# Thirteen row tiles transposed by TensorE instead of by the DMA

## The edit

Tiles 36 to 48 (`BY_PE` = 36) are transposed by TensorE in iterations 34 to 46, right after the keys of iteration i: eight float16 transposes of 128 by 128 into bank 6, seen as float16. ScalarE copies the bank into `xT` after the two activations on the keys. Bank 6 is also the bank of the whole tiles' sums. In iterations 33, 38 and 41 `add_units` now follows the iteration's steps, and in 38 and 41 it waits for ScalarE's copy; `keep_ah` and `degrees` now follow the units' halves on ScalarE and VectorE. Tiles 0 to 35 are transposed by the DMA as before.

```diff
+BY_PE = 36
+        turn_bank = bank[6][:, :].bitcast(F16)
+            def turn_tile(t):
+
+                pe.wait_ge(s["hi_made"], t + 1)
+                pe.wait_ge(s["lo_made"], t + 1)
+                if t > BY_PE:
+                    pe.wait_ge(turned[(t - 1) % 3], 16 * ((t - 1) // 3) + 16)
+                after(pe, s["ah_made"], sum(1 for i in TILES_K if i < t - 2))
+                for c in range(2 * C):
+                    r = nc.tensor.transpose(turn_bank[:, c * P:(c + 1) * P], natural(t)[:, c * P:(c + 1) * P], ident16[:])
+                r.then_inc(s["steps_turned"], 1)
...
-                if i in TILES_K:
-                    add_units(TILES_K[i])
+                if BY_PE <= i + 2 < T:
+                    turn_tile(i + 2)
                 for m in PLAN.get(("k", i), ()):
                     add_step(m)
+                if i in TILES_K:
+                    if BY_PE <= i + 2:
+                        pe.wait_ge(turned[(i + 2) % 3], 16 * ((i + 2) // 3) + 16)
+                    add_units(TILES_K[i])
...
+            def keep_turned(t):
+
+                act.wait_ge(s["steps_turned"], STEPS_ALL + t - BY_PE + 1)
+                act.wait_ge(s["g_made"], t - OFF + 1)
+                stored(act, t - OFF)
+                F(xT[:, t, :, :], turn_bank.rearrange("p (a n) -> p a n", n=P), ACT.Copy).then_inc(turned[t % 3], 16)
+
             def turn(t):
 
-                if t < T:
+                if t < BY_PE:
...
+                if i >= 0 and BY_PE <= i + 2 < T:
+                    keep_turned(i + 2)
+                for u in ends("k", i):
+                    unit_high(u)
                 if i in TILES_K:
                     keep_ah(TILES_K[i])
-                for u in ends("k", i):
-                    unit_high(u)
...
+                for u in ends("k", i):
+                    unit_low(u)
                 if i in TILES_K:
                     degrees(TILES_K[i])
-                for u in ends("k", i):
-                    unit_low(u)
```

## The computation

```python
deg = jnp.maximum(segment_sum(ones, dst, 6250), 1.0)
xn = _layernorm(x)
x = x + gnn(xn, src, dst, deg, W1, b1, W2, b2) + mix(xn[None], qkv_weight, proj_weight, proj_bias)[0]
x = x + ffn(_layernorm(x)[None], ...)[0]
# gnn: agg = segment_sum(xn[src], dst); xn @ W1.T + b1 + (agg / deg) @ W2.T + b2
# mix: q, k = relu, v; per head  vk = v.T @ k  over all rows; q @ vk / sum; then proj
# ffn: softmax-pooled gate picks 2 of 8 experts for all rows; gelu(x @ w1 + b1), gelu(h @ w2 + b2)
```

## The kernel as it stood

| | |
|---|---|
| time, median of 3 (lowest, highest) | 1514.26 us (1512.04, 1514.55) |
| profiled execution, its time and its span | 1514.39 us, 1512.4 us |
| TensorE matmul busy | 1365.2 us, 90% |
| GpSimd busy | 791.0 us, 52% |
| 782 gathers, mean of one on GpSimd | 957 ns, first at 189.4 us, last issued at 1190.2 us |
| the 49 transposes by DMA, to landing, median | 5.4 us |
| one 128 by 128 weight load in float16 (line 674) | 98 ns |
| chain that ended last | PE 42%, POOL 37%, issue 13%, DVE 3%, DMA 2% |

### Its profile

The page is one execution under the profiler, slowest core; times in us unless marked ns, Lnnn a source line. Parts: engine busy times, 40 slices in busy tenths (PEclk is TensorE's granted clock), DMA queues, the critical chain, the costliest instruction groups (busy, mean ns, idle before and its releaser), DMA issues.

```text
span 1512.4 us, 22445 instructions
## 1 busy us (share of the span) xinstructions
PE 1365.2 (90%) x7490; PEld 611.3 (40%) x7490; DVE 933.8 (62%) x2175; ACT 643.8 (43%) x1063; POOL 791.0 (52%) x846
## 2 busy tenths in 40 slices
PE   6888999998999999799799799976978879999997
PEld 3444443434444443344244334432423334444443
DVE  7686721215677776477577657745646567666677
ACT  6786712211344443244244334422423336555554
POOL 3211267776777777777777777777777300000000
PEclk9998999999999999899899889988989989999999
DMA  9976789996777787777777777777777431233222
GB/s 266 285 174 169 185 204 237 234 264 209 230 241 246 242 247 233 231 244 242 238 238 247 240 225 243 245 228 236 236 225 249 141 119 37 106 111 111 89 101 100
DMA packets 166451, 308.12 MB, mean 204 GB/s; under 512 B 71954, under 2 KB 74540, under 8 KB 166100
## 3 DMA queue, kind: packets, MB, share of 16 engines
q0 software_dynamic: 62560, 205.05, 45.6%
q1 hardware_dynamic: 36112, 58.90, 11.9%
q10 hardware_dynamic: 67684, 42.96, 11.4%
HBM read 254.50 MB, written 39.49 MB: 194 GB/s over the span
## 4 chain that ended last, share of the span: by engine, by line
PE 42%; POOL 37%; issue 13%; DVE 3%; DMA 2%; ACT 0%; SPq 0%; DVEq 0%; ACTq 0%
POOL ring L630 37%; PE bank L674 9%; PE bank L675 9%; PE bank L679 9%; PE bank L792 3%; PE bank L794 3%; PE bank L793 3%; PE bank L745 2%; DMA xT<-xT 1%; DVE ring L1768 1%; DMA ring<-table,src_col 0%; PE bank L730 0%; PE bank L759 0%; PE bank L758 0%; DVE work L1778 0%
## 5 line engine op out<-in xcount | busy, mean ns | idle before, releaser
L630 POOL DMA_INDIRECT ring<-table,src_col x782 | 748.3, 957 | 254.4 <-issue 235.9
L674 PE MATMUL bank<-wts,xT 128*128 128x512 f16 x588 | 224.8, 382 | 11.0 <-DMA xT<-xT 7.0
L675 PE MATMUL bank<-wts,xT 128*128 128x512 f16 x588 | 224.7, 382 | 0.0
L745 PE MATMUL bank<-ring,hot 128*32 128x512 f16 x1564 | 128.8, 408 | 95.3 <-DMA ring<-table,src_col 81.1
L674 PE MATMUL bank<-wts,work 128*128 128x512 f16 x392 | 156.9, 400 | 0.1
L675 PE MATMUL bank<-wts,work 128*128 128x512 f16 x392 | 155.8, 397 | 0.0
L679 PE MATMUL bank<-wts,xT 128*128 128x512 f16 x588 | 151.5, 380 | 0.0
L1032 ACT ACTIVATE units<-bank 128x512 f16<-128x512 f32 x66 | 39.5, 599 | 226.7 <-PE bank L745 207.9
L1375 DVE SCALAR_TENSOR_TENSOR units<-bank,units 128x512 f16<-128x512 f32 x66 | 45.4, 688 | 138.5 <-ACT units L1032 137.7
L1038 ACT ACTIVATE work<-bank,rd 128x512 f32<-128x512 f32 x49 | 33.7, 688 | 166.0 <-DVE rd L1422 166.0
L679 PE MATMUL bank<-wts,work 128*128 128x512 f16 x392 | 102.8, 386 | 0.0
(11 more groups left out here) (283 smaller groups left out, 2594.9 us busy)
## 6 DMA issues: line engine op xcount, KB each, us to landing
x_rows<-work ACTq DMA_DIRECT2D x49, 256.0 KB, 3.8
ring<-table,src_col POOLq DMA_INDIRECT x782, 3.8
work<-in_x ACTq DMA_DIRECT2D x48, 256.0 KB, 4.9
ring<-x_rows SPq DMA_DIRECT2D x12, 1024.0 KB, 5.1
out_x<-ring SPq DMA_DIRECT2D x12, 1024.0 KB
table<-xT SPq DMA_DIRECT2D x45, 256.0 KB, 3.6
ring<-in_x SPq DMA_DIRECT2D x42, 256.0 KB, 3.6
xT<-in_L_mix_qkv_weight SPq DMA_DIRECT2D x2, 1024.0 KB, 10.2
```

The lines of the kernel that those rows point to most:

```text
L630: pool.indirect_dma_start(ring[:, k, :], None, table[:, :], bass.IndirectOffsetOnAxis(ap=ap, axis=0)).then_inc(sem, 16)
L674: mm(out_, wh(c), mh(c), start=first and c == 0, stop=False)
L675: mm(out_, wh(c), ml(c), start=False, stop=False)
L745: r = mm(ps_unit[a:a + WIDE, :], hot[:, u % 2, DEEP * j + k, :], ring[:, slot(n, j), h * D:(h + 1) * D], start=(k == 0 and h == 0), stop=( ...
```

## Measured

The kernel now needs 0.53% more time.

| | before | after |
|---|---|---|
| median | 1514.33 us (42 executions) | 1523.93 us (42 executions) |
| lowest, highest | 1510.51, 1547.97 us | 1519.72, 1531.26 us |
| span of the profiled execution | 1512.4 us | 1520.6 us |

The ratio is 1.0053, with a 95% interval of 1.0038 to 1.0067. The changed kernel is slower, by 8.0 us of 1514.33 by the ratio and by 9.6 us by the medians. The executions of the kernel before fall into two groups, 31 from 1510.5 to 1518.3 us and 11 from 1524.6 to 1548.0 us.

What follows compares the result with a forecast made beforehand. The prediction took gather issue, held to TensorE's pace in the K loop, to set the end. Transposes 8.5 us plus two copy waits of 0.7 us, partly hidden, gave about 9 us: 1523 us, 8 chances in 10 for 1517 to 1528.

Steps and rivals of the forecast that it cites:

- The DMA transposes held up nobody: Iterations 34 to 46: no wait for a transposed tile shows, so removing thirteen DMA transposes gains nothing, despite DMA share 1.05.
- TensorE busy all the time at a clock of 1.00: Between about 250 and 330 us, TensorE has no idle time at granted clock 1.00, so added work lands on the busiest engine.
- The price of the transposes: K loop: eight 128-column transposes take 0.43 to 0.78 us, say 0.65; thirteen tiles add 8.5 us to TensorE.
- The waits for the copy: Iterations 38 and 41: TensorE waits for ScalarE's copy before the sums, about 0.7 us each.
- Iteration 44: There TensorE already waits for a unit, so part of the new transposing work is hidden; no separate size given.
- The end sees it: Gather issue times set the end; TensorE's extra K-loop time, about 9 us, delays gathers nearly in full and isn't made up.
- the ring of gathers: K loop: no slack left; five steps take TensorE 25.5 us, 20 gathers 25.0 us, and GpSimd already waits four times.

## Review

### Why the prediction was right

The main cause: the change makes TensorE 8.2 us longer in the K loop, by its transposes and by its waits for ScalarE's copy, in a stage where GpSimd's gathers already wait for TensorE. GpSimd's waits for TensorE grew from 18.5 to 27.3 us over the kernel, 6.5 us of that in the K loop. The end follows the last gather, so the kernel took 1523.9 us in place of 1514.3.

**The DMA transposes held up nobody.** The prediction read this from a trace in which TensorE never waited for a turned tile in this stage, and for that trace it is right: with TensorE's transposes made but unused and every tile still turned by the DMA, the kernel took 1516.5 us, less than the changed one. As a statement on the kernel it was too simple. With only the order of the change and all tiles by the DMA, TensorE waited three times for a late tile, 11.5 us, and the kernel took 1527.1 us. The change has thirteen tiles fewer that can be late, and its spread is narrower (1519.7 to 1531.3 us against 1510.5 to 1548.0 us). It isn't free of the risk: with ScalarE's copy moved behind the unit's half, one of the tiles that the DMA still turns landed after 18.7 us, in the slowest execution of that kernel. That late transposes also make the long executions of the kernel before is argued; no trace of one was taken.

**TensorE busy all the time at a clock of 1.00.** The prediction said this for 250 to 330 us, from a row that ends at 300 us. From 300 to 325 us the kernel before has TensorE busy for 22.88 of 25 us, at a granted clock of 0.93. That is the wait in iteration 44 and the slower clock behind it.

**The price of the transposes.** The prediction bounded eight of them by 0.43 and 0.78 us and took 0.65, 8.5 us in all. They cost 0.446 us an iteration, 5.8 us in all: this term was sized too high. The matmuls follow each other after 0.056 us and the weight loads of 98 ns are hidden. The Trainium skill ("TensorE: Matmul & The Clock Gate", Back-to-back issue gap) gives two spacings for 128 columns, about 81 ns in a stream with weight loads and about 56 ns for the isolated gap; this trace agrees with the second, in runs of eight where every matmul has its own load.

**The waits for the copy.** Two of 0.7 us were expected in the iterations with `add_units`. They cost 1.17 us each (9.17 - 7.56 - 0.44, and 8.74 - 7.13 - 0.44): ScalarE's copy of 1024 columns takes 1.03 us and begins only after its two activations on the keys. With the two tiles given back to the DMA both iterations were as long as before the change.

**Iteration 44.** The prediction said that part of the new work is hidden in a wait for a unit, and its sum of about 9 us counts 0.9 us for that. With the transposes made but unused, all 0.45 us of them were hidden: the step that waits for the unit began 3.52 us after the last matmuls of the keys, in place of 3.53. In the changed kernel ScalarE copies the tile before it works on the unit, and the step began after 4.26 us, 0.73 us later; with the copy moved behind the unit's half it was 3.53 us again. So the copy cost more than the wait had hidden. The rest of this iteration's length is the granted clock: behind the step it fell to its lower level in the kernel before (1.6 us) and in the changed one (1.4 us), and it stayed at 1.00 with the transposes unused, with the copy moved, and with the new order alone, there after the same wait of 2.1 us as in the kernel before. Why it fell in some and not in others is open. The two traces compared both have it, so it takes only 0.2 us from their difference.

The sum is twelve transposed tiles at 0.446 us, 5.4 us, two waits of 1.17 us, 0.73 us in iteration 44, less 0.2 us of clock: 8.2 us, where the prediction had about 9. The mechanism, more work for TensorE where the gathers already wait for it, held. That the sum came so near is in part luck: the transposes were sized 2.7 us too high for thirteen tiles, the copy's two waits 0.9 us too low, and its third, in iteration 44, wasn't foreseen.

**The end sees it.** The prediction said that the delay passes on nearly in full because the ring of gathers has no slack in the K loop. GpSimd's waits there grew from 2.7 to 9.2 us, which is the 8.2 us less the 1.7 us by which this execution's K loop began earlier; they grew by 1.1 us more in the first layer and by 1.2 us behind it, and in the eight traces the gathers' stretch is 982 us plus GpSimd's waits for TensorE, within 2 us. The spans end 322 to 327 us after the last gather. Whether TensorE's time costs only where GpSimd waits for it is less well shown. The same 104 transposes put into the second stage, where TensorE is idle for gathers at times, came with 1.5 us more of GpSimd's waits there. But their time (ratio 1.0009, up to 1.0056) doesn't exclude the full 5.8 us, and their lowest execution was 4.8 us above the lowest of the kernel before. A plan with more steps in the K loop, made to shorten GpSimd's waits, didn't shorten the time (1525.0 us): TensorE then waited for arrivals, and GpSimd waited 12.2 us in one piece in the first layer.

### What to carry to other kernels

Moving work from a busy DMA to the engine that is 100% busy cost time here, because nobody waited for that DMA; read first who waits, and then how close the landing is to its limit (8.8 us of about 12 before the change, 19.8 us after the mere reordering). When an engine copies the result out of a shared bank, count its queue too: here a 1.03 us copy delayed TensorE by 0.73 us in one iteration and by 1.17 us in two others. Two iterations of equal work can differ by 1.6 us through the granted clock alone, so compare the matmuls' spacing before an iteration's length is put down to the change. To see what a delay does to the end, sum the waits of the engine that feeds the critical stream.

### What the runs showed of the hardware

A DMA transpose from memory of the core to memory of the core was dear for its bytes. Between 250 and 345 us of the kernel before, 3.41 MB of transposes took 30.7% of the DMA engines and 19.62 MB of gathers 71.0%, so 2.5 times the share for a megabyte; with the transposes of TensorE unused it was 2.1 times. "TRN2 transpose DMAs are as fast as regular DMAs", says the Trainium skill ("Advanced Engine Details and Errata", X-Bar Transpose (TRN2)). The share for a megabyte doesn't bear that out here, but the transposes moved packets of 248 bytes and the gathers packets of 3275 bytes, and no run separates the transposing from the size of the packets.

More work made a kernel faster: the new order with 104 unused transposes took 1516.5 us, without them 1527.1 us. In the traces the DMA share was 0.83 to 0.97 with them and 1.03 to 1.13 without, at nearly the same bytes of transposes, and the transposes landed within 6.4 us with them and after up to 19.8 us without. Which of the two, the share or the late landings, brings the other isn't separated.

The granted clock after a short wait isn't fixed by the wait: after 2.1 us of idle TensorE in iteration 44 the next 512-column matmuls came 0.43 us apart in the kernel before and 0.22 us apart with the new order alone.
